# Row loads of the routed groups moved from SyncE's queue to ScalarE's, one group earlier

**Profiler page.** The page is one execution under the profiler, slowest core; times in us unless marked ns, Lnnn a source line. Parts: engine busy times, 40 slices in busy tenths (PEclk is TensorE's granted clock), DMA queues, the critical chain, the costliest instruction groups (busy, mean ns, idle before and its releaser), DMA issues.

```text
span 1071.1 us, 16253 instructions
## 1 busy us (share of the span) xinstructions
PE 875.3 (82%) x6127; PEld 613.9 (57%) x6127; DVE 672.3 (63%) x1287; ACT 517.0 (48%) x665; POOL 206.9 (19%) x216
## 2 busy tenths in 40 slices
PE   5887999999899999999999999999992314625553
PEld 4434677876565676677667887777881312611111
DVE  6376367636455656667766666665543976766983
ACT  4523422234534644555566455556432996434651
POOL 5000010471010110111111111000111001546554
PEclk8997899999899999999999999999996556556765
DMA  9994004348477476567756777766665362024128
GB/s 330 344 369 158 1 1 162 148 190 280 148 206 229 135 222 208 177 204 228 227 189 217 235 235 240 241 205 214 190 195 155 118 219 90 1 91 146 40 78 197
DMA packets 136508, 194.40 MB, mean 181 GB/s; under 512 B 10108, under 2 KB 86012, under 8 KB 136173
## 3 DMA queue, kind: packets, MB, share of 16 engines
q1 hardware_dynamic: 124267, 162.95, 45.5%
q0 software_dynamic: 11184, 30.09, 10.6%
q10 hardware_dynamic: 978, 0.30, 0.1%
HBM read 145.63 MB, written 47.69 MB: 180 GB/s over the span
## 4 chain that ended last, share of the span: by engine, by line
PE 56%; DVE 19%; DMA 7%; ACT 7%; issue 6%; POOL 3%; SPq 0%; DVEq 0%; ACTq 0%; POOLq 0%
PE ps L1894 30%; PE ps L1904 15%; DMA xbs<-xs_rows 4%; DVE wbuf L1300 3%; ACT wbuf L832 3%; PE ps L1884 2%; PE ps L1816 2%; POOL xg_rows L697 2%; DVE bst L1032 1%; PE ps L1915 1%; PE ps L1788 1%; DMA area<-og_rows,back 1%; DMA acc_rows<-xbs,slot 1%; DVE hbuf L1280 1%; POOL area L721 1%
## 5 line engine op out<-in xcount | busy, mean ns | idle before, releaser
L1894 PE MATMUL ps<-area,wbuf 128*128 128x256 f16 (+11 forms) x3840 | 440.0, 276 | 1.1 <-ACT area L822 1.1
L1894 PEld LDWEIGHTS ps<-area,wbuf 128*128 128x128 f16 x3840 | 373.9, 98 | 59.8 <-issue 3.4
L1300 DVE SCALAR_TENSOR_TENSOR wbuf<-area,wbuf 128x2048 f16<-128x2048 f32 x96 | 217.3, 2290 | 110.5 <-ACT wbuf L832 110.5
L1904 PE MATMUL ps<-wbuf,area 128*128 128x512 f16 (+5 forms) x960 | 211.3, 379 | 0.1
L832 ACT ACTIVATE wbuf<-area 128x2048 f16<-128x2048 f32 x96 | 179.9, 1905 | 0.0
L642 POOL DMA_INDIRECT acc_rows<-xbs,slot x40 | 63.8, 1596 | 506.1 <-DVE xbs L1335 343.0
L1904 PEld LDWEIGHTS ps<-wbuf,area 128*128 128x128 f16 (+5 forms) x960 | 98.8, 104 | 103.3 <-DVE area L1289 0.9
L1280 DVE SCALAR_TENSOR_TENSOR hbuf<-ps,sil 128x512 f32<-128x512 f32 (+11 forms) x112 | 60.5, 540 | 69.1 <-PE ps L1894 68.9
L803 ACT ACTIVATE sil<-ps 128x512 f32<-128x512 f32 (+11 forms) x112 | 52.9, 473 | 87.5 <-PE ps L1894 87.4
L810 ACT CAST area<-hbuf 128x512 f16<-128x512 f32 (+5 forms) x48 | 28.6, 595 | 123.1 <-DVE hbuf L1280 123.1
L813 ACT CAST area<-hbuf 128x304 f16<-128x304 f32 (+5 forms) x64 | 27.6, 431 | 100.0 <-DVE hbuf L1280 100.0
(11 more groups left out here) (356 smaller groups left out, 958.7 us busy)
## 6 DMA issues: line engine op xcount, KB each, us to landing
area<-_L_ffn_gate_up_proj_dram SPq DMA_DIRECT2D x128, 512.0 KB, 4.5
area<-in_L_ffn_down_proj_dram SPq DMA_DIRECT2D x32, 1024.0 KB, 7.4
xs_rows<-area SPq DMA_DIRECT2D x1, 17192.5 KB, 51.1
area<-in_L_ffn_Wg_dram SPq DMA_DIRECT2D x8, 1024.0 KB, 5.9
xbs<-xs_rows SPq DMA_DIRECT2D x24, 264.5 KB, 9.1
area<-in_L_ffn_Wd_dram SPq DMA_DIRECT2D x8, 512.0 KB, 6.7
acc_rows<-rtb POOLq DMA_DIRECT2D x1, 2304.0 KB, 14.6
wbuf<-in_x_dram SPq DMA_DIRECT2D x4, 512.0 KB, 6.1
```

What stands on the lines that cost most here:

```text
L1300: dve.scalar_tensor_tensor(out=wbuf[:, at, 1, c * CH:(c + 1) * CH], in0=stage[:, n % NSTG, :], scalar=WSCALE, in1=wbuf[:, at, 0, c * CH:(c ...
L1894: last = pe.matmul(to[:, j * n:(j + 1) * n], wbuf[:, par, wh, n0:n0 + P], xT(at, n)[:, xh * CC + k, :], start=first, stop=(k == CC - 1 and ...
L1904: last = pe.matmul(to[0:m, :], hT(n)[:, kk, hh, b0:b0 + m], wbuf[:, par, wh, n0:n0 + C], start=(kk == 0 and hh == 0 and wh == 0), stop=(kk ...
```

**Starting point.**

- median of 3 runs: 1074.56 us (1066.68 to 1078.0)
- profiled execution, its own time: 1073.82 us
- span of its trace: 1071.1 us
- TensorE (PE) busy: 875.3 us, 82%
- VectorE (DVE) busy: 672.3 us, 63%
- ScalarE (ACT) busy: 517.0 us, 48%
- GpSimd (POOL) busy: 206.9 us, 19%
- DMA, HBM read and written: 180 GB/s over the span

**Task.**

```python
def _L0_ffn_ref(hidden_states, ln_weight, router_weight, gate_up_proj, down_proj, ...):   # E = 16, TOP_K = 4
    x = _rmsnorm(hidden_states, ln_weight).reshape(-1, H)          # 1024 x 512
    probs = jax.nn.softmax(x @ router_weight, axis=-1)
    top_vals, top_idx = jax.lax.top_k(probs, TOP_K)
    aff = jnp.zeros((T, E), x.dtype).at[jnp.arange(T)[:, None], top_idx].set(top_vals)
    gu = jnp.einsum('th,ehi->eti', x, gate_up_proj)                # 512 -> 2 x 1024
    gate, up = jnp.split(gu, 2, axis=-1)
    expert_out = jnp.einsum('eti,eih->eth', jax.nn.silu(gate) * up, down_proj)
    routed = jnp.einsum('te,eth->th', aff, expert_out)
    sh = jax.nn.silu(x @ shared_gate_w) * (x @ shared_up_w)
    return (routed + sh @ shared_down_w).reshape(B, S, H)
```

**Modification.** SyncE keeps only the row loads of the first routed group. ScalarE issues those of all later groups, from its own DMA queue: in window `w`, ahead of converting weight pieces 4 and 5 of group `w + 1`, it loads the rows of group `w + 2`, under the same two waits as before.

```diff
                     if c == 5:
-                        for b, (b0, m) in enumerate(blocks[w]):
-                            if r == 0:
-                                sp.wait_ge(s_scat, 16 * TT * K0)
-                            elif slot_before(w, b) is not None:
-                                sp.wait_ge(s_xtr, block0[NSW] + slot_before(w, b))
-                                sp.wait_ge(s_slot, slot_before(w, b))
+                        for b, (b0, m) in enumerate(blocks[w] if r == 0 else []):
+                            sp.wait_ge(s_scat, 16 * TT * K0)
                             sp.dma_start(xs[0:m, b, :].bitcast(I32),
                                          xs_dram[BASES[r] + b0:BASES[r] + b0 + m, :]).then_inc(s_xsl[b], 16)
...
+            def load_rows(w, b):
+
+                b0, m = blocks[w][b]
+                act.wait_ge(s_xtr, block0[NSW] + slot_before(w, b))
+                act.wait_ge(s_slot, slot_before(w, b))
+                if w == NSW + 1 and b == 0:
+                    act.wait_ge(s_scat, 16 * TT * K0)
+                r0 = BASES[w - NSW] + b0
+                act.dma_start(xs[0:m, b, :].bitcast(I32), xs_dram[r0:r0 + m, :]).then_inc(s_xsl[b], 16)
+
...
                 if w + 1 == NSW:
                     for b in range(len(blocks[NSW])):
                         rows_in(NSW, b)
+                if NSW < w + 2 < NWIN:
+                    for b in range(len(blocks[w + 2])):
+                        load_rows(w + 2, b)
                 if NSW <= w + 1 < NWIN:
                     convert(w + 1, 4)
                     convert(w + 1, 5)
```

**Forecast.** The prediction took TensorE to bound the sixteen routed groups, so only its gaps count: 1074.6 us less 6.5 us of waits for row loads, with nothing for ScalarE's issues, makes 1068.1 us. It predicted 1068.5 us, between 1062 and 1075 us.

**Effect.** Faster: a run takes 1.2% less time than it did.

| | before | changed |
|---|---|---|
| median | 1075.02 us (1066.68 to 1078.36, 17 runs) | 1062.17 us (1055.20 to 1065.84, 17 runs) |
| ratio | | 0.9883, 95% interval 0.9859 to 0.9907 |
| span of the trace | 1071.1 us | 1057.4 us |
| PE busy | 875.3 us, 82% | 867.8 us, 82% |
| ACT busy | 517.0 us, 48% | 516.6 us, 49% |

12.85 us less (1075.02 - 1062.17), by the interval 10.0 to 15.2 us (1075.02 times 0.0093 and 0.0141).

What follows compares the result with a forecast made beforehand.

Steps and rivals of the forecast that it cites:

- the sum: Whole kernel: 1074.6 us less 6.5 us of TensorE's waits for row loads, giving 1068.1 us.
- The gaps of TensorE are 6.47 us together: Routed groups, 290 to 790 us: TensorE busy 493.53 of 500.00 us, so other engines count only through 6.47 us of gaps.
- Removing a wait gives back the wait: Late, narrow routed groups: the transposes' eight waits for the row load vanish, and their 6.5 us is won in full.
- The loads are issued a whole group, 32 us, earlier: Row loads of routed groups: issued some 32 us earlier, with 9.1 us to land, so none stays on the path.
- the late gaps: Late, narrow routed groups: TensorE's transposes wait eight times for the row load, 6.5 us in all, 1.4 us at most.
- ScalarE's issues cost nothing: ScalarE's queue, ahead of converting pieces 4 and 5: 37 issues at 0.445 us, about 1 us a group, counted as nothing.
- The path to 1084.6 us: Rival, each routed group: issues and waits delay conversions and reach TensorE; 16.5 us paid, 6.5 us won.
- 1068.5 us, between 1062 and 1075: Whole kernel: predicted time and range; chances 0.14 faster by over 1%, 0.80 within 1%, 0.06 slower by over 1%.

**Why the time was right and the sum was not.**

The main cause: in the first routed group TensorE waited 4.48 us for the rows of the second one. SyncE's program has these rows behind the fifth weight piece. SyncE was at the pieces in front of that one until 259.14 us, the fifth then stood until VectorE's last split of the group before had freed its staging buffer, at 259.95 us, and the rows, issued at 261.06 us, took 10.54 us to land. The granted clock behind the gap was 0.66, so that 48 matmuls took 8.51 us in place of 6.36. With this one load moved to ScalarE, and every other left with SyncE, the stretch from the first group's transposes to its down projection fell from 39.27 to 32.65 us. The other loads together gave 3.9 us: with all but that one moved, the stretch behind it, up to the last group, fell from 494.26 to 490.38 us, and the first one stayed at 38.88.

- **The gaps of TensorE are 6.47 us together.** This step failed. It took the sum from 290 to 790 us as that of all sixteen groups, but the first group runs from about 250 us. The same wait counted from 240 us is 11.0 us in nine, not 6.5 us in eight, and the ninth, 4.5 us, is by far the longest. The forecast also said that the wide groups last longer and so have no such gap; this one stands in the first group, the widest. The list of the row loads gave the hint: its first issue is at 246.1 us.
- **Removing a wait gives back the wait.** In the late groups it gave less: 6.5 us of waits went, 2.6 us of new waits came, in the down projection, for VectorE's low part of the hidden values; 3.9 us was left. In the first group it gave more, 6.61 us for 4.48, since the clock (0.66, then 1.00) stayed up. These two errors and the missed gap made 10.5 us where 6.5 was forecast.
- **The loads are issued a whole group, 32 us, earlier.** Wrong. The load for the last group was issued 8.87 us ahead of its transposes before (753.19 to 762.06 us) and 16.84 us after (730.13 to 746.97), so 8.0 us earlier, and the second group's 7.9 us. The forecast, as the title of the change, read "a group ahead" from the loop and not from the waits: SyncE issued a load at the start of the window that transposes it, ScalarE does so late in the window before. The load also landed in 4.7 us, not 9.1. Both are more than the late gaps needed.
- **ScalarE's issues cost nothing.** Nearly right. 37 issues at a median of 0.380 us are 14 us of ScalarE's queue, and almost all of it stayed off TensorE's path. Not in the first group: the three issues push back two conversions, which only the next group reads, but VectorE's splits of these stand in front of the running group's hidden values. With SyncE issuing all rows, two pieces earlier, that stretch took 32.06 us and not 32.66; the stretch behind it took 490.37 and 490.36 us, the same. The path to 1084.6 us, on which these issues reach TensorE in each group, wasn't taken.
- **1068.5 us, between 1062 and 1075.** Measured 1062.17 us, inside the lower edge by 0.17 us, which is luck: the sum lacked the largest gap. The ratio of 0.9883 is a gain of 1.2%; for over 1% the forecast gave 0.14, and 0.80 for less than that. The stretches in which the change acts give 9.0 to 10.5 us of the measured 12.85 (interval 10.0 to 15.2). The rest, 2.3 to 3.8 us, lies in stretches with unchanged code, the first of which took 243.32 and 249.03 us in two executions of the kernel before. That spread is wide enough for it; whether a part of it belongs to the change in some other way was not settled, and the times of the kernels with a part of the change, or with another way to bring the rows early, leave that open: all were better than their stretches say, by 4.6 to 7.5 us.

Moment or queue: with the loads left in SyncE's queue but behind the third weight piece the two stretches took 32.06 and 490.37 us, as good as with the change. With ScalarE's queue but the old weight split awaited they took 33.38 and 491.63: the rows of the second group were issued only 1.1 us sooner than before, but landed in 5.8 us and not 10.5. What cost the time was the place behind the fifth piece; a queue of their own is one way out of it, two pieces earlier in the old queue is another.

**What to carry to other kernels.**

Before a gap is priced, list the waits of that kind over the whole program, not over the stretch that looks steady: the one at the edge, where a stage fills up, can be worth more than all the regular ones. A small load that somebody waits for shouldn't stand in a queue behind large ones that nobody waits for yet; moving its issue up in the same queue is as good as another queue, if the buffer is free by then. A gap of TensorE of a few microseconds may cost its clock as well, so it is worth more than its length. And two traces are compared from an event that both have: here the starts of one and the same stage lay up to 5.7 us apart by themselves.

**What was not expected of the hardware.**

- All three executions with the wait in the first group (4.48, 3.78 and 3.97 us long) show the slower matmuls behind it: 8.51, 8.44 and 8.63 us for 48 that take 6.36 us else. None of the executions without the wait does. The late waits, at most 1.8 us, left the clock at 1.00. The Trainium skill, "TensorE: Matmul & The Clock Gate", section "What's actually happening", has an idle TensorE fall to 1.2 GHz; the trace agrees, with 0.66 over 270 to 280 us.
- Where the DMA engines were full (share 1.08 from 260 to 270 us in the kernel before, 1.07 from 250 to 260 us with that one load moved), the same three row blocks took 10.54 us to land in SyncE's queue and 6.3 us in ScalarE's, with equal bytes. The Trainium skill, "DMA: Bandwidth & Descriptors", section "Queues, rings and completion order", says that each DMA engine takes turns between the queues that have work for it. The two landings agree with that, as a load alone in its queue then needn't wait for all of the pieces in the other; but the moments of issue differ as well. With the same weight split awaited, and an issue 1.1 us sooner, it was 5.8 us in ScalarE's queue.
- The granted clock from 100 to 110 us was 0.52, 1.00, 0.90 and 0.83 in four executions of two kernels that have the same instructions there, and the routed groups behind it began up to 5.7 us apart. What sets it was not looked into.
